# Five more staging buffers in the fifth expert's place, rounded rows made first, first output values written by GpSimd, and three sets of up banks in a vision transformer with experts

## The chip, the cores and the metric

The kernel runs on one core of a Trainium2 chip. The metric is device time in microseconds (us) of one execution. The kernel before took 323.0 us as the median of 3 runs (322.34 to 324.05). TensorE (PE), VectorE (DVE), ScalarE (ACT), GpSimd (POOL) and SyncE (SP) each run a program of their own in order and meet at semaphores; SP mostly issues transfers (DMA).

## The reference

32 images of 96x96x3 are cut into 36 patches each, which gives 1152 tokens of 256 numbers. One attention layer without softmax and one layer with experts follow, each behind a normalisation of the rows.

```python
h = patches @ W_proj.T + b_proj + pos_emb                 # 1152 x 256
x = layernorm(h)
s = q @ k.T                                               # 16 heads of 16, q and k from x
attn = where(causal, 1 + s + 0.5*s*s, 0)
h = h + (attn @ v / (attn.sum(-1) + 1e-6)) @ Wo.T
x = layernorm(h)
scores = softmax(x @ gate_w.T)                            # 8 experts, the best two kept
y = sum over e of comb[:, e] * ((silu(x @ w1[e]) * (x @ w3[e])) @ w2[e])     # 256 -> 704 -> 256
h = h + y + (silu(x @ sw1) * (x @ sw3)) @ sw2             # shared expert, 256 -> 384 -> 256
```

## The kernel before, in words

The 1152 tokens are 9 tiles of 128 rows. The work has five stages, one after the other.

*Patches and first normalisation.* SP loads the patches into `px`, which lies in the memory of the experts 4 and 5 (of 0 to 7); TensorE projects them (L909) and turns the normalised rows.

*Attention.* It goes in 11 groups of three images, with ACT squaring scores (L491) and DVE masking them (L652).

*Output projection and second normalisation.* For each tile T: TensorE projects (`oproj`, L1015), DVE adds to the residual (`ln_res`, L595), takes the statistics (L599, L603), ACT takes the root (`std_dev`, L464), DVE takes the reciprocal (L607) and writes the normalised row tile to `xh2` (`ln_apply`, L611). TensorE turns it (`x2t`, L1022), ACT evicts (`x2_ev`, L515), TensorE makes the routing logits (L1028). Aside, each row is split in a rounded 16-bit part, made by ACT (`x2_high`, L519), and a rest, made by GpSimd (L420); GpSimd's queue writes both to `x2d` in memory (L422), from where the rows are gathered later. ScalarE's order is `x2_ev(T-1)`, `std_dev(T+1)`, `x2_high(T-1)`, and GpSimd waits with L420 of tile T until `ln_apply` of tile T+1 is done.

*Routing and shared expert.* DVE chooses two experts for each token and builds tables that say which token stands in which slot of 25 blocks of 128 rows (L719 to L805). The tables `gate_b`, `rhs_b` and `hot_p` lie in the memory of the last expert; TensorE sums them up in 18 matmuls (`slot_table`, L1094). Beside it the shared expert runs, for each tile `s_up` (24 matmuls, L1039, into the banks `UP`), Silu on ACT (`g_act`, L537), the product on DVE (`g_mul`, L812), `s_down` (L1087) and the addition (`y_add`, L817). When a tile's addition is done, ACT's queue writes it out (`acc_init`, L542); the experts later add to it in memory.

*Experts.* For each block b: `up(b)` (24 matmuls), Silu and product, splitting in two 16-bit parts (L566, L863), a transposing DMA (`turn_hid`, L323), `down(b)`, weighting (`y_ev`, L856), and an indirect DMA that adds to the output (L444). `up(b)` needs the gathered rows (`gather`, L425) turned by a transposing DMA (`turn_x`, L304). TensorE's order is up(0), up(1), up(2), down(0), up(3), down(1) and so on.

*Weights of the experts.* They arrive as 48 chunks of 128x704 or 128x768 float32 numbers, six for each expert: 0 to 3 are the up weights, 4 and 5 the down weights. SP loads a chunk into a stage buffer (L246), ACT makes its rounded part (`chunk_hi`, L256), DVE the rest (`chunk_lo`, L262), which raises `w_lo` by one. A load waits until the chunk that had its stage buffer before has been converted. There are 16 stage buffers. Chunks are converted in order: 10 during attention, 18 beside the shared expert's tiles 2 to 8 (`IN_SHARED`), the rest beside the first blocks (`IN_BLOCK`). `STAGE_OF` gives each chunk's buffer, `LOADS_AT` says after which block SP issues the last loads. The order of the loads is the order of SP's program, so a transposing DMA stands behind all loads ahead of it.

## Time and profile before

| | |
|---|---|
| median of 3 runs | 323.0 us (322.34 to 324.05) |
| the profiled execution's own time | 324.55 us |
| its span, first to last instruction | 322.8 us |
| granted TensorE clock, mean | 0.974 |
| busy: PE, DVE, ACT, POOL | 87%, 62%, 43%, 30% |
| HBM read | 28.98 MB |

The span is what the engines' rows cover; the profiled execution took 1.75 us more than its span. Durations below come from this one execution. A busy share is an average over stages with different limits, so the stages are read one by one, through the order of time of each engine and the waits in brackets behind a row.

### The profile page before, as it was taken

What the parts mean: (1) busy time and instruction counts of PE and PEld (TensorE: products, weight loads), DVE (VectorE), ACT (ScalarE), POOL (GpSimd) and SP (SyncE); (2) the same over time, 40 slices, a digit from 0 to 9 for tenths busy, and PEclk for the clock granted to TensorE, in tenths of its full rate; (3) what the DMA queues carried; (4) which work ended last, traced back from release to release, by engine and by line L of the source; (5) the groups of instructions that cost most, each with busy time, mean ns of one, the idle gap of its engine ahead of it and who ended that gap; (6) DMA issues with size and microseconds to landing.
All of it is one profiled execution on the core that took longest, in us unless ns stands there. A gap on an engine that the chain in (4) does not pass through costs nothing.

```text
span 322.8 us, 7147 instructions
## 1 busy us (share of the span) xinstructions
PE 281.2 (87%) x2462; PEld 214.7 (67%) x2462; DVE 198.7 (62%) x439; ACT 137.9 (43%) x274; POOL 95.8 (30%) x156
## 2 busy tenths in 40 slices
PE   3979979999978786799977998699999999999970
PEld 1668868777766686699844665466767666676750
DVE  0287768898867858988878777344344434434430
ACT  0114279888823360056767555232322233232210
POOL 3790000000001560052101453434435354432331
PEclk9999999999979997999999999799999999999995
DMA  6990002325007421099999899766879788785631
GB/s 192 402 368 35 2 15 85 95 84 191 11 2 239 154 82 51 0 319 302 358 298 230 174 238 228 126 109 127 136 126 125 150 141 142 126 136 95 105 36 24
DMA packets 70050, 47.28 MB, mean 146 GB/s; under 512 B 50817, under 2 KB 62977, under 8 KB 69889
## 3 DMA queue, kind: packets, MB, share of 16 engines
q1 hardware_dynamic: 62672, 35.79, 44.8%
q0 software_dynamic: 5328, 8.00, 14.0%
q10 hardware_dynamic: 2016, 3.02, 2.7%
q8 instruction: 23, 0.38, 0.5%
q14 instruction: 11, 0.08, 0.1%
HBM read 28.98 MB, written 5.90 MB: 108 GB/s over the span
## 4 chain that ended last, share of the span: by engine, by line
PE 66%; DVE 15%; ACT 6%; DMA 6%; issue 3%; SPq 1%; POOLq 1%; ACTq 0%; DVEq 0%
PE bank L895 13%; PE bank L896 13%; PE bank L897 13%; PE bank L909 6%; PE bank L1039 4%; PE bank L970 3%; PE bank L1087 3%; PE bank L955 2%; PE bank L979 2%; DMA fw<-xh 2%; DMA experts<-in_w_proj 2%; DMA stage<-in_L_ffn_w 2%; DVE xh L611 1%; PE bank L1137 1%; PE bank L1136 1%
## 5 line engine op out<-in xcount | busy, mean ns | idle before, releaser
L895 PE MATMUL bank<-experts,fw 128*128 x200 | 63.1, 316 | 7.7 <-DVE experts L262 3.5
L444 POOL DMA_INDIRECT out<-fw,row_of x25 | 40.8, 1632 | 81.1 <-DVE fw L856 64.9
L897 PE MATMUL bank<-experts,fw 128*128 (+1 forms) x201 | 63.3, 315 | 0.0
L896 PE MATMUL bank<-experts,fw 128*128 x200 | 63.1, 315 | 0.0
L848 DVE SCALAR_TENSOR_TENSOR fw<-bank,fw 128x352 f32<-128x352 f32 x50 | 26.0, 524 | 54.4 <-ACT fw L559 54.4
L559 ACT ACTIVATE fw<-bank 128x352 f32<-128x352 f32 x50 | 22.9, 462 | 70.9 <-PE bank L897 70.8
L425 POOL DMA_INDIRECT xh<-x2d,row_of x25 | 26.6, 1064 | 49.0 <-DMA fw<-xh 23.3
L895 PE MATMUL bank<-experts,xa 128*128 x126 | 34.4, 273 | 1.7 <-DVE xa L879 1.7
L896 PE MATMUL bank<-experts,xa 128*128 x126 | 34.3, 273 | 0.0
L897 PE MATMUL bank<-experts,xa 128*128 x125 | 34.1, 273 | 0.0
L909 PE MATMUL bank<-experts 128*128 128x256 f32 x108 | 28.5, 417 | 5.6 <-DMA experts<-in_w_proj 5.6
L895 PEld LDWEIGHTS bank<-experts,fw 128*128 128x128 f16 x200 | 19.7, 99 | 18.4 <-issue 9.1
L420 POOL TENSOR_TENSOR experts<-xh,experts 128x256 f16<-128x256 f32 x9 | 6.1, 676 | 81.4 <-ACT experts L519 81.4
L909 PEld LDWEIGHTS bank<-experts 128*128 128x128 f32 x108 | 21.7, 209 | 10.0 <-issue 4.3
L1039 PE MATMUL bank<-xa,shared_w 128*128 128x128 f32 x216 | 27.5, 285 | 0.0
L1039 PEld LDWEIGHTS bank<-xa,shared_w 128*128 128x128 f32 x216 | 27.0, 201 | 0.5
L897 PEld LDWEIGHTS bank<-experts,fw 128*128 128x128 f16 (+1 forms) x201 | 19.8, 99 | 10.2
L896 PEld LDWEIGHTS bank<-experts,fw 128*128 128x128 f16 x200 | 19.7, 99 | 10.0 <-issue 0.2
L566 ACT ACTIVATE ob<-fw 128x704 f16<-128x704 f32 x24 | 19.0, 790 | 15.7 <-DVE fw L848 10.5
L652 DVE SCALAR_TENSOR_TENSOR experts<-experts,amask 108x432 f32<-108x432 f32 x44 | 24.4, 601 | 0.2
L491 ACT ACTIVATE experts<-bank,one 108x432 f32<-108x432 f32 x44 | 23.7, 626 | 0.5 <-PE bank L955 0.4
L863 DVE SCALAR_TENSOR_TENSOR ob<-fw,ob 128x640 f16<-128x640 f32 x24 | 19.6, 818 | 0.0
(180 smaller groups left out, 521.1 us busy)
## 6 DMA issues: line engine op xcount, KB each, us to landing
experts<-in_L_ffn_w SPq DMA_DIRECT2D x14, 352.0 KB, 4.9
stage<-in_L_ffn_w SPq DMA_DIRECT2D x9, 352.0 KB, 4.2
experts<-in_patches SPq DMA_DIRECT2D x7, 384.0 KB, 8.7
shared_w<-in_L_ffn_w SPq DMA_DIRECT2D x6, 352.0 KB, 5.4
stage<-in_L_ffn_w SPq DMA_DIRECT2D x5, 384.0 KB, 5.5
shared_w<-in_L_ffn_sw SPq DMA_DIRECT2D x3, 384.0 KB, 4.8
experts<-in_L_ffn_w SPq DMA_DIRECT2D x3, 384.0 KB, 6.2
x2d<-experts POOLq DMA_DIRECT2D x9, 128.0 KB, 2.0
```

The costliest lines, as they stand in the source:

```text
L425: pool.indirect_dma_start(xblk[:, b % AHEAD, :], None, x2d, bass.IndirectOffsetOnAxis(row_of[:, b:b + 1], 0)).then_inc(s(f"x_in{b % AHEAD} ...
L444: pool.indirect_dma_start(acc, bass.IndirectOffsetOnAxis(row_of[:, b - 2:b - 1], 0), ysb[:, b % 2, :], None, compute_op=ALU.add).then_inc( ...
L491: nc.scalar.activation(probs[0:GT, a, 4 * r:4 * r + 4, :], bank[2 + r][0:GT, 0:4 * GT].rearrange("p (h q) -> p h q", h=4), ACT.Square, bia ...
L559: nc.scalar.activation(gate[:, i * HALF:(i + 1) * HALF], bank[2 * i][:, 0:HALF], ACT.Silu, scale=1 / (XS * WS)).then_inc(s(f"ba{i}"), 1)
L652: v.scalar_tensor_tensor(pr, pr, 1.0, amask[0:GT, :].unsqueeze(1).to_broadcast([GT, 4, GT]), ALU.add, ALU.mult).then_inc(s("a_rdy"), 1)
L848: v.scalar_tensor_tensor(hid[:, i * HALF:(i + 1) * HALF], bank[2 * i + 1][:, 0:HALF], 1 / (XS * WS), gate[:, i * HALF:(i + 1) * HALF], ALU ...
L863: v.scalar_tensor_tensor(hl[:, b % 2, HID + HLAST:HL], hid[:, 0:HFULL], HS, hl[:, b % 2, 0:HFULL], ALU.mult, ALU.subtract).then_inc(s("bh_ ...
L895: t.matmul(psum, stat(0), lo, start=first, stop=False)
L896: t.matmul(psum, stat(0), hi, start=False, stop=False)
L897: return t.matmul(psum, stat(1), hi, start=False, stop=last)
L909: ins = t.matmul(bank[4 + T % 2][:, 0:D], px[:, T, k * P:(k + 1) * P], wproj_in[:, k * D:(k + 1) * D], start=k == 0, stop=k == PDC - 1)
L1039: ins = t.matmul(bank[UP[T % 2] + i][:, m * P:(m + 1) * P], shared_w[:, o:o + P], x2T[:, T, k, :], start=k == 0, stop=k == DC - 1)
```

## The change

1. There are 21 stage buffers: five more lie in the memory of expert 4, which is free once the patches have been projected. Chunks 10 to 14 are loaded into them at that point, ahead of chunks 3 to 9. The shared expert's weights are loaded before, with the first three chunks.
2. `gate_b` and `hot_p` move to the scratch memory `fw`, `rhs_b` to the memory of expert 5, so the five buffers in the last expert's memory need not wait for the tables. Chunks 15 to 40 are loaded in another order, and the loads of the last chunks (`LOADS_AT`) come after blocks 4 and 5.
3. ScalarE's order in the second normalisation is `x2_ev(T-1)`, `x2_high(T)`, `std_dev(T+1)`; GpSimd no longer waits for `ln_apply(T+1)`.
4. The first output values are written by GpSimd's queue, three tiles behind the first gathers and six before the third block, and no longer by ACT's.
5. `up(b)` waits for four of its expert's six chunks, `down(b)` for all six.
6. `s_up` has three sets of banks, `s_down` the banks 4 and 5. TensorE runs `s_up` of the tiles 2, 3 and 4 ahead of the table.
7. `IN_BLOCK` is (2,2,3,3,3,3,2,1,1).

```diff
-IN_BLOCK = (3, 3, 3, 3, 3, 3, 2)
-STAGES = 16
+IN_BLOCK = (2, 2, 3, 3, 3, 3, 2, 1, 1)
+STAGES = 21
...
-LOADS_AT = ((39, 40, 41), (), (42,), (43, 44, 45), (46, 47))
+LOADS_AT = ((), (), (), (), (44, 45, 46), (47,))
...
-        gate_b = later[:, 0:2 * TILES * (BLOCKS + 1)].rearrange("p (j b) -> p j b", j=2 * TILES)
...
+        fifth = experts[:, 4 * 2 * WEXP:5 * 2 * WEXP].bitcast(F32)
...
-        UP = (2, 0)
+        UP = (2, 0, 6)
...
+            if i == 4 * 6:
+                act.wait_ge(s("w_lo"), 15)
...
+        def down_bank(T):
+            return 5 if T >= 2 and T % 2 == 0 else 4
...
+            sp.wait_ge(s("h_mm"), TILES)
+            for i in range(10, 15):
+                load_chunk(sp, i)
+            for i in range(3, IN_ATTENTION):
+                load_chunk(sp, i)
...
-            for i in range(10, 36):
-                if i == 10:
+            for i in (15, 16, 17, 18, 19, 25, 27, 20, 21, 22, 23, 24, 26, *range(28, 41)):
+                if i == 15:
                     sp.wait_ge(s("o_mm"), GROUPS)
-                elif i == 17:
+                elif i == 20:
+                    sp.wait_ge(s("op_mm"), TILES)
+                elif i == 26:
                     sp.wait_ge(s("x2_out"), 16 * TILES)
                     sp.wait_ge(s("x2_f"), TILES)
-                elif i == 18:
-                    sp.wait_ge(s("table_mm"), 1)
-                elif i == 26:
+                elif i == 31:
                     turn_x(0)
                     turn_x(1)
...
             sp.wait_ge(s("y_mm"), TILES)
-            for i in range(36, 39):
+            for i in range(41, 44):
                 load_chunk(sp, i)
...
             for T in range(TILES):
-                pool.wait_ge(s("xh2_s"), min(T + 2, TILES))
                 pool.wait_ge(s("x2_hi"), T + 1)
...
+            def acc_init(T):
+                pool.wait_ge(s("y_add"), T + 1)
+                pool.dma_start(acc[tokens(T), :], hres[:, T, :]).then_inc(s("acc_init"), 16)
+            for T in range(3):
+                acc_init(T)
             for b in range(BLOCKS + 2):
+                if b == 2:
+                    for T in range(3, TILES):
+                        acc_init(T)
...
                 if T:
                     x2_ev(T - 1)
+                if T < TILES:
+                    x2_high(T)
                 if T + 1 < TILES:
                     std_dev(T + 1, "2", XS ** -2, eps_x[:, :])
-                if T:
-                    x2_high(T - 1)
...
             def s_down(T):
                 pe.wait_ge(s("g_mul"), T + 1)
-                if T >= 2:
+                if T == 1:
+                    pe.wait_ge(s("y_add"), 1)
+                elif T == 2:
+                    pe.wait_ge(s("row_s"), 1)
+                elif T >= 3:
                     pe.wait_ge(s("y_add"), T - 1)
...
-            for T in range(TILES):
+            s_up(2)
+            s_down(0)
+            s_up(3)
+            s_up(4)
+            slot_table()
+            for T in range(1, TILES):
                 s_down(T)
-                if T + 2 < TILES:
-                    s_up(T + 2)
-                if T == 1:
-                    slot_table()
+                if T + 4 < TILES:
+                    s_up(T + 4)
...
-                    pe.wait_ge(s("w_lo"), 6 * b + 6)
+                    pe.wait_ge(s("w_lo"), 6 * b + 4)
...
             def down(b):
                 e = expert_of(b)
+                if b < E:
+                    pe.wait_ge(s("w_lo"), 6 * b + 6)
```

On ScalarE, in the second normalisation, two tiles of the steady part stand in the program before as follows; `std` is the root, `xa<-bank` the eviction, `experts<-xh` the rounded row.

```order
L464 ACTIVATE std<-mv,eps_x 128x1 [waits ag2]
L519 ACTIVATE experts<-xh 128x256 [waits xh2_s]
L515 ACTIVATE xa<-bank 128x256 [waits x2_tr]
L464 ACTIVATE std<-mv,eps_x 128x1 [waits ag2]
L519 ACTIVATE experts<-xh 128x256 [waits xh2_s]
```

In the changed program the same place on ScalarE reads:

```order
L538 ACTIVATE xa<-bank 128x256 [waits x2_tr]
L542 ACTIVATE experts<-xh 128x256 [waits xh2_s]
L487 ACTIVATE std<-mv,eps_x 128x1 [waits ag2]
L538 ACTIVATE xa<-bank 128x256 [waits x2_tr]
L542 ACTIVATE experts<-xh 128x256 [waits xh2_s]
L487 ACTIVATE std<-mv,eps_x 128x1 [waits ag2]
```

The rounded row stood behind the root of two tiles later; now it stands ahead of the root of the next tile.

On TensorE, around the table, the program before has one `s_up` between two `s_down`, and the table behind the second pair; `x11` is a row that repeats.

```order
L1087 MATMUL bank<-shared_w,fw 128x256 [waits g_mul]
L1087 MATMUL bank<-shared_w,fw 128x256 x2
L1039 MATMUL bank<-xa,shared_w 128x128 [waits g_mul]
L1039 MATMUL bank<-xa,shared_w 128x128 x11
L1094 MATMUL bank<-experts 128x125 [waits hot_s]
L1094 MATMUL bank<-experts 128x125 x8
```

Now the same stretch of TensorE, from the first counting matmuls to the table:

```order
L1091 MATMUL bank<-sel,tri 128x72 [waits sel_s,consts]
L1092 MATMUL bank<-sel,ones 128x72
L1053 MATMUL bank<-xa,shared_w 128x128 x12
...
L1053 MATMUL bank<-xa,shared_w 128x128 [waits g_mul]
L1053 MATMUL bank<-xa,shared_w 128x128 x11
L1053 MATMUL bank<-xa,shared_w 128x128 [waits g_mul]
L1053 MATMUL bank<-xa,shared_w 128x128 x11
L1112 MATMUL bank<-experts,fw 128x125 [waits hot_s]
```

Three `s_up` stand ahead of the table with one `s_down` between them, so eight `s_down` and four `s_up` are left behind it instead of seven and five.

On SP's queue, at the start of the experts, before: the transposing DMA of block 2 follows three loads, and that of block 3 five more transfers.

```order
L246 DMA shared_w<-in_L_ffn_w 128x704 [waits y_mm]
L246 DMA shared_w<-in_L_ffn_w 128x704 x2
L304 DMA_TRANSPOSE fw<-xh 128x4x128 [waits x_in2,bg1]
L323 DMA_TRANSPOSE xa<-ob 128x11x128 [waits bh_lo]
L246 DMA stage<-in_L_ffn_w 128x704 [waits w_lo]
L246 DMA stage<-in_L_ffn_w 128x3x256 [waits w_lo]
L246 DMA xh<-in_L_ffn_w 128x2x256 [waits w_lo]
L246 DMA xh<-in_L_ffn_w 64x256 x2
L304 DMA_TRANSPOSE fw<-xh 128x4x128 [waits x_in3,bg1]
```

And now:

```order
L251 DMA stage<-in_L_ffn_w 128x704 [waits w_lo]
L251 DMA xh<-in_L_ffn_w 128x704 [waits w_lo]
L251 DMA stage<-in_L_ffn_w 128x3x256 [waits w_lo]
L251 DMA shared_w<-in_L_ffn_w 128x2x256 [waits y_mm]
L251 DMA shared_w<-in_L_ffn_w 64x256 x2
L251 DMA shared_w<-in_L_ffn_w 128x704 x2
L320 DMA_TRANSPOSE fw<-xh 128x4x128 [waits x_in2,bg1]
L339 DMA_TRANSPOSE xa<-ob 128x11x128 [waits bh_lo]
L320 DMA_TRANSPOSE fw<-xh 128x4x128 [waits x_in3,bg1]
```

The loads of chunks 38 to 43 now all stand ahead of the turn of block 2, the third of them behind the conversion of chunk 27, and none stand between it and the turn of block 3.

## Rows read from the trace of the kernel before

**Rows 1.** Stretches: length, busy PE, PEld, DVE, ACT, POOL, clock, DMA share, GB/s.
```profile
160.00:207.00 47.00, 39.32 (x265) 25.70 (x264) 34.86 (x58) 26.44 (x43) 15.79 (x11) 0.96 1.08 229
207.00:264.00 57.00, 57.00 (x415) 39.63 (x414) 24.04 (x50) 17.18 (x30) 23.17 (x19) 1.00 0.75 126
```

**Rows 2.** DVE in order of time, second normalisation: start, us, line, operation.
```profile
100.70 0.40 DVE L611 TENSOR_SCALAR xh<-hres,mv,rstd 128x256 f32<-128x256 f32 x1
...
102.42 0.83 DVE L611 TENSOR_SCALAR xh<-hres,mv,rstd 128x256 f32<-128x256 f32 x1
...
113.16 0.84 DVE L611 TENSOR_SCALAR xh<-hres,mv,rstd 128x256 f32<-128x256 f32 x1
```

**Rows 3.** POOL in order of time, same stretch; in brackets idle time before, releaser.
```profile
103.40 0.56 POOL L422 DMA_DIRECT2D x2d<-experts  x1 [0.30 <-POOL experts L420]
...
113.18 0.67 POOL L420 TENSOR_TENSOR experts<-xh,experts 128x256 f16<-128x256 f32 x1 [0.63 <-ACT experts L519]
```

**Rows 4.** ACT in order of time, end of that stretch and start of routing.
```profile
112.43 0.29 ACT L464 ACTIVATE std<-mv,eps_x 128x1 f32<-128x1 f32 x1 [1.28 <-DVE mv L603]
112.63 0.40 ACT L519 ACTIVATE experts<-xh 128x256 f16<-128x256 f32 x1
...
116.85 1.28 ACT L530 ACT_TABLE_LOAD   x1
118.15 0.26 ACT L530 ACTIVATE ob<-ob 128x72 f32<-128x72 f32 x1
```

**Rows 5.** PE in order of time, behind the table.
```profile
137.46 1.56 PE L1087 MATMUL bank<-shared_w,fw 128*128 128x256 f32 x6 [0.98 <-DVE fw L812]
138.86 2.84 PE L1039 MATMUL bank<-xa,shared_w 128*128 128x128 f32 x24
141.54 1.46 PE L1087 MATMUL bank<-shared_w,fw 128*128 128x256 f32 x6
```

**Rows 6.** DVE in order of time, the last tiles of the shared expert.
```profile
158.16 0.56 DVE L812 TENSOR_TENSOR fw<-bank,fw 128x384 f32<-128x384 f32 x1 [0.33 <-ACT fw L537]
...
160.78 1.69 DVE L262 SCALAR_TENSOR_TENSOR experts<-experts 128x704 f16<-128x704 f32 x2
```

**Rows 7.** The chain that ended last, in order of time: start, us, what.
```profile
163.94 6.58 DMA fw<-xh
...
176.54 1.20 issue
...
193.10 5.76 DMA stage<-in_L_ffn_w
```

**Rows 8.** PE in order of time: starts of up(0), up(1) and up(7).
```profile
160.17 0.31 PE L895 MATMUL bank<-experts,fw 128*128 x1
...
165.23 0.32 PE L895 MATMUL bank<-experts,fw 128*128 x1 [1.32 <-DVE fw L848]
...
204.36 0.47 PE L895 MATMUL bank<-experts,fw 128*128 x1 [3.53 <-DVE experts L262]
```

**Rows 9.** SP's queue in order of time: issue of transfers.
```profile
160.37 1.30 SPq L246 DMA_DIRECT2D shared_w<-in_L_ffn_w  x3
...
168.67 2.15 SPq L246 DMA_DIRECT2D stage<-in_L_ffn_w  x2
...
172.65 1.23 SPq L304 DMA_TRANSPOSE fw<-xh  x1
```

**Rows 10.** Stretches as in rows 1, around block 2 and in block 7.
```profile
164.00:166.00 2.00, 0.77 (x5) 0.43 (x6) 1.55 (x3) 1.33 (x4) 0.00 (x0) 1.00 1.04 377
...
204.00:206.00 2.00, 1.64 (x6) 0.96 (x7) 0.20 (x1) 0.00 (x0) 1.58 (x1) 0.50 0.98 182
206.00:208.00 2.00, 2.00 (x12) 1.17 (x10) 0.00 (x0) 0.34 (x1) 0.99 (x1) 0.74 0.77 109
```

**Rows 11.** Time to landing of the loads L246 issued from 40 to 80 us.
```profile
DMA to landing us min/median/max: 2.4/2.8/4.0
```

**Rows 12.** Time to landing of all loads to `stage` up to 210 us.
```profile
DMA to landing us min/median/max: 2.8/5.2/13.6
```

More of the change, by code:

```diff
@@ L223, in vit_moe @@
             shared_w[:, i * STAGE:(i + 1) * STAGE] for i in range(3)] + [
-            later[:, i * STAGE:(i + 1) * STAGE] for i in range(5)]
+            later[:, i * STAGE:(i + 1) * STAGE] for i in range(5)] + [
+            fifth[:, i * STAGE:(i + 1) * STAGE] for i in range(5)]
         assert 5 * STAGE <= WEXP and len(stages) == STAGES and len(STAGE_OF) == CHUNKS
@@ L292, in _ @@
                         sp.dma_start(hres[:, lo:hi, :], pos_rows[:, lo:hi, :]).then_inc(s(f"pos_in{i}"), 16)
-            for i in range(IN_ATTENTION):
+            for i in range(3):
                 load_chunk(sp, i)
@@ L866, in _ @@
                 mul(b)
[L867 removed]
+                if b < len(IN_BLOCK):
                     chunk_lo(dve, beside_block(b)[0])
@@ L1034, in s_up @@
                     i, m = part // SHC, part % SHC
[L1035 to L1036 removed]
+                    if T >= 3 and part == 0:
+                        pe.wait_ge(s("g_mul"), T - 2)
                     for k in range(DC):
                         o = (i * DC + k) * SHID + m * P
[L1039 removed]
+                        ins = t.matmul(bank[UP[T % 3] + i][:, m * P:(m + 1) * P], shared_w[:, o:o + P], x2T[:, T, k, :],
                                        start=k == 0, stop=k == DC - 1)
```

41 lines of the change are left out of this document (17 added, 24 removed).

## The prediction

> **What bounds the kernel now.** I read the stretches first, then the chain that ended last, then each engine in order of time around the places that the change touches. From 207 us on TensorE is busy without a gap, 57.00 of 57.00 us [rows 1]; nothing in the change touches a block behind the seventh, so what is won or lost ahead of 207 us goes into the time one to one. Ahead of it three things hold the end.
>
> In the second normalisation DVE's chain sets the pace. The reader is to see one instruction that has two durations: L611 takes 0.40 us for the second tile and 0.83 or 0.84 for six of the nine, from 102.42 to 113.16 [rows 2]. Each long one stands beside GpSimd's L420, as at 113.18, which starts 0.02 us later and takes 0.67 us [rows 3]. From 100.70 to 102.42, without such a meeting, a tile took 1.72 us; from 102.42 to 113.16 there are five steps, 2.15 each.
>
> In routing and shared expert TensorE waits for tables (0.98 us ahead of 137.46 is the last of these waits), and then is the engine that the experts wait for, with 1.40 us for `s_down` and 2.68 for `s_up`, by starts [rows 5]. DVE is nearly as full: it adds, multiplies and converts chunks, with 0.33 us of wait in a late tile [rows 6].
>
> In the first experts TensorE is busy 39.32 of 47.00 us [rows 1]. The gaps are 1.32 us ahead of up(1) and 3.53 ahead of up(7) [rows 8], 1.20 ahead of up(3), and one ahead of up(2) that ends when the turned rows have landed, 6.58 us behind 163.94 [rows 7].
>
> All times below are those of the trace before, so that each shift can be read there.
>
> **Second normalisation: -2.4 us.** `x2_high(T)` now stands ahead of the root of tile T+1. `ln_apply` ends 0.40 us behind its start, ACT begins some 0.03 later (my reading of the usual handover), needs 0.40 and finds 1.28 us of idle time ahead of the root [rows 4]. GpSimd follows 0.15 us later, the distance from ACT's end at 112.63 + 0.40 [rows 4] to L420 at 113.18, and needs 0.67 [rows 3]. That ends at 0.40 + 0.03 + 0.40 + 0.15 + 0.67 = 1.65 us, just ahead of the next `ln_apply` at 1.72. So the two no longer meet: six times 0.43 us is 2.6. TensorE has little slack in the last three tiles, where `s_up(0)` is spread over them; I take off 0.2. Bounds: 2.6, and nothing if the meeting only moves.
>
> The row shows the meeting as 0.43 us more on DVE. The Trainium skill, SBUF — State Buffer, section "Who interferes with whom", says that DVE in its two-port modes and GpSimd lock one shared port pair for a whole instruction, and that the first to start keeps the other out. By that rule GpSimd's descriptor work of L422, 1.95 to 2.51 us behind the start of one `ln_apply` and so 0.23 into the next, would wait for DVE's end, up to 0.17 us, push the next L420 into the next `ln_apply`, and the stage would win 1.6 instead of 2.6. I stay with the row.
>
> **Start of routing: -0.2 us.** The last `x2_high` no longer stands between the last eviction and the table load at 116.85 [rows 4], which can start 0.3 us earlier. The Exp at 118.15 is then released by DVE's difference, at about 117.9.
>
> **Table, banks and five early chunks: 0.** TensorE does three `s_up` and one `s_down` in the wait for the tables instead of two and two. DVE makes the tables without waiting for TensorE, so the rows of the slots are no earlier. Behind the table TensorE has eight `s_down` and four `s_up`, 8 x 1.35 + 4 x 2.68 = 21.5 us from 137.0 on, that is 158.5 at best. But the last `s_down` waits for the last `g_mul`, and DVE has 18 chunks, eight additions and six products left. Now DVE's last `g_mul` ends at 158.72 [rows 6]. Walking the new order by these durations (an addition waits for its `s_down`, then product, then three chunks of 0.85, half of the 1.69 for two) I get 158.65, so up(0) still begins at 160.0, against 160.17 now [rows 8]. The early chunks only free the transfer queue. Bounds: 0, and -1.7 if DVE were no limit.
>
> **First output values, split waits: 0.** Nine transfers move from ACT's queue to GpSimd's, 0.56 us each if like L422 [rows 3]. The first add into the output waits for them, but it comes only with block 0's result, behind down(0), which follows up(2) at 170.7, while the ninth addition stands ahead of block 0's product on DVE. If that cover were gone, nine times 0.56 plus 0.30, 7.7 us, would stand ahead of that add. What ACT gains: it no longer waits for the ninth addition ahead of its next conversion and Silu of block 0, so up(1) loses its gap of 1.32 [rows 8]. This is given back at once, since up(2) waits for something else. `up(b)` with four chunks: what up(7) needs (chunk 45) is the second chunk beside block 6, exactly the place where chunk 47 stood. No gain from the wait itself.
>
> **Start of the experts: +0.8 us.** This is the part that speaks against the change. `turn_x(2)` now stands behind the loads of chunks 38 to 43. The load of chunk 40 waits for the conversion of chunk 27, at 160.78 + 1.69 = 162.4 [rows 6]. It and the five transfers behind it need 0.43 us each [rows 9], so the turn is issued at 165.0 instead of 163.94. It lands when the loads ahead of it have landed. Seven chunks of 0.36 to 0.39 MB from 159.5 on and six writes of 0.13 MB are 3.4 MB, at 377 GB/s [rows 10] 9.0 us from 161.1, minus about 1 for the writes that fall in an earlier gap: 169.1. With 2 us for the turn itself up(2) starts at 171.2, against 170.7 now: +0.5. TensorE does up(0) and up(1) in 2 x 3.6 us and is done at 167.4; it is then idle for 3.8 us. After the 3.53 us ahead of up(7) the clock was at its lower level of 1.2 GHz, 0.50 from 204 to 206 and 0.74 in the mean from 206 to 208 [rows 10]: 2 x 0.50 + 2 x 0.26 = 1.5 us lost. I expect the same here: +1.5. And the 1.20 ahead of up(3) goes, as `turn_x(3)`, issued at 172.65 behind five transfers from 168.67 on [rows 9], has nothing ahead of it now: -1.2. Together +0.8. Bounds: the turn may land with the latency of the loads in an empty queue, -0.5 with no fall of the clock, which gives -1.7; or each of the six transfers takes 1.07 us as two do at 168.67 and the turn 6.58 more, 175.4, which gives +5.
>
> **Block 7: -2.85 us.** Chunk 44 has the place of chunk 46: its load stands behind `turn_hid(4)`, and ACT stops for it ahead of Silu of block 6. It was issued at 193.10 and took 5.76 us [rows 7], behind five other transfers. Now no load is issued from 165 to 192, so I take 2.8 to 4.0 [rows 11], and it is there in time. What stays is the chain from the end of up(6): Silu, product, rounding, rest, weighting and the conversion of chunk 45, 4.2 us, against 2.1 of `down(4)`; the gap is 2.2 instead of 3.53, -1.35. A gap of that length I expect not to lower the clock, as the one between 164 and 166, clock 1.00, did not [rows 10], -1.5. Bounds: -2.85, and 0 if the load still comes late.
>
> **Sum.** -2.4 - 0.2 + 0.8 - 2.85 = -4.65. The span of 322.8 becomes 318.15, the profiled execution's own 324.55 becomes 319.9. It lay 1.55 above the median of the runs, 323.0, which becomes 318.35; I say 318.4.
>
> **Rivals.**
> - *The clock stays up ahead of up(2)*: -1.5, 316.9. For it: the gap is near the one that brought it down. Chance 0.18.
> - *The meeting of L420 and L611 stays* (the margin is 0.07 us): +2.4, 320.8. Chance 0.12.
> - *Block 7 stays as it is*: chunk 44 lands late, +2.85, 321.2. For it: the load is still issued late, one block ahead of its use. Against it: the empty queue. Chance 0.11.
> - *The turn of block 2 comes at the far bound*, 175.4: +4.2, 322.6, no change. For it: TensorE already waits there, and the queue ahead of it is longer. Chance 0.05.
> - *Slower*: the same place, with the turn held as long as the slowest load to `stage`, 13.6 us [rows 12]: issued at 165.0, landed at 178.6, 7.4 us behind my 171.2, 325.8. It decides from a landing behind 177.5 on. Against it: at 377 GB/s that is 2.7 MB more than is queued. Chance 0.04.
> - The forecast: 0.50.
>
> **Range and chances.** A measurement tells 0.5% from no change, 1.6 us, so faster means below 321.4. The two cheap rivals end at 320.8 and 316.9, block 7's at the edge. Faster 0.85, same 0.10, slower 0.05. The range takes in 316.9 with part of the -1.7 of the banks at the low end, and block 7's rival at the high end: 315.6 to 321.7.
>
> **What would show it.** L611 at 0.40 us in all nine tiles and 1.72 us from tile to tile; the table load directly behind the last eviction; no gap ahead of up(1), one of 3 to 4 us ahead of up(2) with a half clock behind it; `turn_x(2)` issued about 1 us later behind up(0)'s start than now; no gap ahead of up(3); ACT no longer waiting for a load ahead of Silu of block 6, and about 2 us ahead of up(7) at the full clock. It would be wrong if L611 still took 0.83, if the first experts waited for turned rows beyond 5 us, or if a chunk's load were waited for beside the shared expert.

## Result: slower, by the turned rows of block 2

| | before | changed |
|---|---|---|
| median | 323.0 us (4 executions) | 326.1 us (324.1 to 328.7, 4 executions) |
| ratio, 95% interval | | 1.0087, 1.0045 to 1.0129 |
| the profiled execution's own time | 324.55 us | 325.18 us |
| its span | 322.8 us | 323.3 us |
| granted TensorE clock, mean | 0.974 | 0.970 |

A second measurement, the last experiment below, gave 325.6 against 322.1, ratio 1.0102 (1.0044 to 1.0159). The forecast was 318.4 us, at most 321.7; "slower" had a chance of 0.05. Ratios leave out executions more than 1.5% above the fastest of their kernel, so they can differ by some tenths of a per cent from the quotient of two medians.

The stretches of the changed kernel, with the columns of [rows 1], show where to look. TensorE is as full as before from 207 us on, and less full ahead of it, with a mean clock of 0.89 in place of 0.96:

```profile
160.00:207.00 47.00, 37.48 (x249) 24.70 (x247) 30.13 (x51) 23.56 (x38) 16.43 (x10) 0.89 0.89 195
207.00:264.00 57.00, 57.00 (x415) 39.47 (x413) 25.77 (x52) 18.04 (x32) 25.73 (x20) 1.00 0.87 135
```

**The second normalisation** does what was forecast. DVE of the changed kernel in order of time, to be read against [rows 2]; L625 is now `ln_apply`:

```profile
100.68 0.40 DVE L625 TENSOR_SCALAR xh<-hres,mv,rstd 128x256 f32<-128x256 f32 x1
102.40 0.40 DVE L625 TENSOR_SCALAR xh<-hres,mv,rstd 128x256 f32<-128x256 f32 x1
104.12 0.40 DVE L625 TENSOR_SCALAR xh<-hres,mv,rstd 128x256 f32<-128x256 f32 x1
```

and GpSimd beside it, where L435 is the rest of the rounded row and L437 its write [rows 3]:

```profile
103.34 0.67 POOL L435 TENSOR_TENSOR experts<-xh,experts 128x256 f16<-128x256 f32 x1 [0.20 <-ACT experts L542]
104.30 0.56 POOL L437 DMA_DIRECT2D x2d<-experts  x1 [0.30 <-POOL experts L435]
```

L435 ends at 104.01, and the next L625 starts at 104.12. Each tile takes 1.72 us instead of 2.15.

**Beside the table** a loss stands that the forecast did not have. TensorE in order of time: L1112 is the table, L1105 `s_down`, L1053 `s_up`.

```profile
128.72 0.69 PE L1112 MATMUL bank<-experts,fw 128*128 128x125 bf16 x9 [1.04 <-DVE fw L802]
131.23 0.69 PE L1112 MATMUL bank<-experts,fw 128*128 128x125 bf16 x9 [1.82 <-DVE fw L802]
132.53 2.39 PE L1105 MATMUL bank<-shared_w,fw 128*128 128x256 f32 x6 [0.61 <-DVE hres L831]
134.72 3.68 PE L1053 MATMUL bank<-xa,shared_w 128*128 128x128 f32 x24
138.24 1.46 PE L1105 MATMUL bank<-shared_w,fw 128*128 128x256 f32 x6
```

The waits in brackets add up to 3.47 us, and the next two groups take 6.07 us; the later ones show 1.46 and 2.84, 4.30 together. The clock fell to its lower level of 1.2 GHz (stretches of TensorE alone; the third number from the end is the clock):

```profile
132.00:134.00 2.00, 1.47 (x5) 0.76 0.00 0
134.00:136.00 2.00, 2.00 (x10) 0.50 0.00 0
136.00:138.00 2.00, 2.00 (x17) 0.88 0.24 70
```

**The start of the experts** is where the time goes. SyncE's queue in order of time, L251 being a chunk's load, L320 the turn of a block's rows and L339 that of the hidden values [rows 9]:

```profile
117.34 0.35 SPq L251 DMA_DIRECT2D xh<-in_L_ffn_w  x1
145.43 3.03 SPq L251 DMA_DIRECT2D experts<-in_L_ffn_w  x5
...
159.44 0.38 SPq L251 DMA_DIRECT2D stage<-in_L_ffn_w  x1
159.86 3.79 SPq L251 DMA_DIRECT2D shared_w<-in_L_ffn_w  x5
163.75 1.24 SPq L320 DMA_TRANSPOSE fw<-xh  x1
165.04 5.96 SPq L339 DMA_TRANSPOSE xa<-ob  x1
```

No load is issued for 28 us, then 16 chunks in 18.3 us, and the turn of block 2 stands at their end. The chain that ended last, in order of time [rows 7]:

```profile
163.75 8.00 DMA fw<-xh
171.76 0.21 issue
171.96 0.47 PE bank L909
```

and TensorE's own row for it, at the start of up(2), beside that of up(7) [rows 8]:

```profile
171.96 0.47 PE L909 MATMUL bank<-experts,fw 128*128 x1 [7.30 <-DMA fw<-xh]
...
205.24 0.32 PE L909 MATMUL bank<-experts,fw 128*128 x1 [2.22 <-DVE experts L269]
```

This gap of 7.30 us is the largest single loss; experiment 12 shows what it decides. Behind it the clock is down, as the number ahead of the last two shows in these stretches of TensorE; the last two are the share of time that the transfer engines are busy, and GB/s:

```profile
166.00:170.00 4.00, 0.00 (x0) 0.65 1.54 296
170.00:174.00 4.00, 2.04 (x8) 0.50 0.77 150
174.00:178.00 4.00, 4.00 (x17) 0.57 0.46 109
```

**The ledger**, changed minus before, from rows of the two profiled executions.

| | before | changed | difference |
|---|---|---|---|
| `row_of` ready | 137.97 | 133.41 | -4.56 |
| from there to the start of up(0) | 22.20 | 23.93 | +1.73 |
| from there to the landing of the turn | 10.35 | 14.41 | +4.06 |
| up(2), from its start to the Silu of its second half | 3.79 | 6.46 | +2.67 |
| from there to the start of up(3) | 3.23 | 1.86 | -1.37 |
| from there to the start of up(8), with block 7 in it | 33.57 | 30.78 | -2.79 |

Of the first line 1.74 us lie ahead of the second normalisation: its first residual addition (`ln_res`) starts at 92.43 against 94.17. 0.36 of this stood at 89.5 us already; the other 1.4 is no effect of the change, as TensorE's clock fell at 91 us in the one execution and not in the other. The second Silu of the last block is at 307.23 against 307.48, and behind it the changed kernel took 0.7 us longer.

### The profile page after: what moved, and what is told of

Read it like the earlier page. It is cut to its first block, busy times and chain, and to the rows that moved or that the text cites. A ratio compares the mean times of both kernels' runs of the same rounds, so it can differ in the third digit from the quotient of the medians.

```text
span 323.3 us, 7142 instructions
## 1 busy us (share of the span) xinstructions
PE 281.1 (87%) x2462; PEld 214.4 (66%) x2462; DVE 195.3 (60%) x439; ACT 138.7 (43%) x274; POOL 103.5 (32%) x165
## 4 chain that ended last, share of the span: by engine, by line
PE 73%; DVE 12%; DMA 5%; ACT 4%; issue 3%; POOLq 1%; SPq 0%; DVEq 0%; ACTq 0%
PE bank L909 15%; PE bank L910 15%; PE bank L911 15%; PE bank L923 7%; PE bank L1053 4%; PE bank L984 3%; PE bank L1105 3%; DMA fw<-xh 2%; PE bank L969 2%; DMA experts<-in_patches 2%; PE bank L993 2%; DVE experts L269 2%; PE bank L1029 2%; PE bank L1160 2%; PE bank L1159 2%
## 5 line engine op out<-in xcount | busy, mean ns | idle before, releaser
L909 PE MATMUL bank<-experts,fw 128*128 x200 | 63.8, 319 | 9.5 <-DMA fw<-xh 7.3
L467 POOL DMA_INDIRECT out<-fw,row_of x25 | 41.5, 1661 | 77.0 <-DVE fw L870 52.1
L910 PE MATMUL bank<-experts,fw 128*128 x200 | 63.7, 318 | 0.0
L440 POOL DMA_INDIRECT xh<-x2d,row_of x25 | 28.7, 1147 | 50.5 <-DMA fw<-xh 22.6
L923 PE MATMUL bank<-experts 128*128 128x256 f32 x108 | 29.2, 425 | 5.3 <-DMA experts<-in_patches 5.2
L435 POOL TENSOR_TENSOR experts<-xh,experts 128x256 f16<-128x256 f32 x9 | 6.0, 668 | 75.1 <-ACT experts L542 75.1
L1053 PE MATMUL bank<-xa,shared_w 128*128 128x128 f32 x216 | 27.0, 283 | 0.0
L1053 PEld LDWEIGHTS bank<-xa,shared_w 128*128 128x128 f32 x216 | 26.3, 198 | 0.4
L580 ACT ACTIVATE ob<-fw 128x704 f16<-128x704 f32 x24 | 19.0, 790 | 15.5 <-DVE fw L862 10.3
L269 DVE SCALAR_TENSOR_TENSOR experts<-experts 128x704 f16<-128x704 f32 (+1 forms) x25 | 21.8, 909 | 0.0
```

Source lines behind the costliest of these rows:

```text
L269: nc.vector.scalar_tensor_tensor(expert_at(i // 6, 1, off, size), staged(i)[:, 0:size], WS, expert_at(i // 6, 0, off, size), ALU.mult, ALU ...
L440: pool.indirect_dma_start(xblk[:, b % AHEAD, :], None, x2d, bass.IndirectOffsetOnAxis(row_of[:, b:b + 1], 0)).then_inc(s(f"x_in{b % AHEAD} ...
L467: pool.indirect_dma_start(acc, bass.IndirectOffsetOnAxis(row_of[:, b - 2:b - 1], 0), ysb[:, b % 2, :], None, compute_op=ALU.add).then_inc( ...
L909: t.matmul(psum, stat(0), lo, start=first, stop=False)
L910: t.matmul(psum, stat(0), hi, start=False, stop=False)
L923: ins = t.matmul(bank[4 + T % 2][:, 0:D], px[:, T, k * P:(k + 1) * P], wproj_in[:, k * D:(k + 1) * D], start=k == 0, stop=k == PDC - 1)
```

## Experiments

Each ran beside the kernel before on one chip; ratios are to that kernel, with 95% intervals. Medians of different sets are compared through the ratios. The first four ran together.

**1. Three loads fewer ahead of the turn** (changed kernel).

```diff
-LOADS_AT = ((), (), (), (), (44, 45, 46), (47,))
+LOADS_AT = ((), (41, 42, 43), (), (), (44, 45, 46), (47,))
...
-            for i in range(41, 44):
-                load_chunk(sp, i)
```

> The changed kernel with one edit: the loads of chunks 41 to 43 come after block 1 instead of ahead of the turn of block 2. Theory Q (the queue): the turn of block 2 lands late because loads stand ahead of it in SP's queue and in the transfer queue, 41 to 43 took 3.79 us to issue and are 1.1 MB. It expects the gap ahead of up(2), 7.30 us, to fall to 3 to 4 us and the half clock behind it (up(2) took 6.5 us instead of 3.6) to go in most runs: 326.1 - 4 - 2.9 = 319.2 us. Theory W (the writes): GpSimd's six output writes, issued between 156 and 160.6 us, fill the same transfer engines; it expects the gap to fall by 1 to 1.5 us alone: 324 to 325.

Measured: 324.0 us, 1.0035 (1.0002 to 1.0068). The turn is issued 2.2 us earlier, at 161.51, and still needs 8.1 us; the gap ahead of up(2) is 4.84 us. So the loads delay the turn, but these three are not the whole of it. The time alone would have fitted theory W as well; experiment 2 decides between the two.

**2. The first output values from ACT's queue again** (changed kernel, part 4 undone).

```diff
 # GpSimd
-            for T in range(3):
-                acc_init(T)
 # ScalarE, beside tile T
+                if T >= 2:
+                    acc_init(T - 2)
...
```

> The changed kernel with one part undone: the first output values are written by ACT's queue, tile by tile as in the kernel before. Theory W expects the gap ahead of up(2) to fall from 7.3 to about 4 us: 322 to 323. Theory Q expects it to stay at 6 us or more, up(1) to be late by 1.3 us again, which the gap hides: within 1 us of the changed kernel, 325 to 327.

Measured: 325.25 us, 1.0058 (1.0023 to 1.0093). Up(2) waits 4.96 us, with 0.90 ahead of up(1) again, and starts 15.0 us behind the start of the last `s_down` (173.40 - 158.39) instead of 16.0 (171.96 - 155.94). The writes have at most that one microsecond in it and are not the cause.

**3. The new normalisation order alone** (kernel before, part 3 done).

```diff
-                pool.wait_ge(s("xh2_s"), min(T + 2, TILES))
...
+                if T < TILES:
+                    x2_high(T)
                 if T + 1 < TILES:
                     std_dev(T + 1, "2", XS ** -2, eps_x[:, :])
-                if T:
-                    x2_high(T - 1)
```

> The kernel before with one part of the change alone: rounded rows made first, GpSimd without its wait. Theory: DVE's L611 falls from 0.83 to 0.40 us in six tiles and all behind it moves up by 2.8 us, nothing gives it back: 323.0 - 2.8 = 320.2 us. Rival: the loads beside the shared expert are paced by the transfers (332 GB/s from 138 to 160 us), so that up(0) comes earlier but up(2) waits for its turned rows by as much more: 323.

Measured: 320.9 us, 0.9924 (0.9890 to 0.9958). That is -2.5 us, where the forecast's first two steps add up to -2.6. This part of the change is better alone than the whole.

**4. The old banks and their order** (changed kernel, part 6 undone).

```diff
-        UP = (2, 0, 6)
+        UP = (2, 0)
...
-            return 5 if T >= 2 and T % 2 == 0 else 4
+            return 4 + 2 * (T % 2)
...
-            s_up(2)
-            s_down(0)
-            s_up(3)
-            s_up(4)
-            slot_table()
-            for T in range(1, TILES):
+            for T in range(TILES):
                 s_down(T)
-                if T + 4 < TILES:
-                    s_up(T + 4)
+                if T + 2 < TILES:
+                    s_up(T + 2)
+                if T == 1:
+                    slot_table()
```

> The changed kernel with the banks and TensorE's order beside the table as before. Theory H: the half clock from 133 to 137.3 us, behind 1.04, 1.82 and 0.61 us of wait around the table, made the first s_down and s_up slow and cost 1.7 us up to up(0), because three s_up ahead of the table leave TensorE idle there; with the old order this half clock goes: about 324.4 with the rest as in the changed kernel. Rival: the order makes no difference to the start of up(0), since DVE is the limit: 326.

Measured: 324.7 us, 1.0017 (0.9980 to 1.0054), and 6.86 us ahead of up(2). The loss at up(2) does not come from the banks. The clock fell behind the table here too (the first `s_down` behind it took 2.83 us), so it is not the banks' order alone that brings it down. The ratio lies 0.7% below the changed kernel's 1.0087, nearer to theory H than to its rival, and the profile does not show why: from `row_of` to up(0) it has 23.87 us against 23.93, and its execution, 326.26 us, was one of the slowest of the ten. What the banks' order is worth stays open.

The next four ran together.

**5. Nine loads moved behind the turn** (changed kernel).

```diff
-LOADS_AT = ((), (), (), (), (44, 45, 46), (47,))
+LOADS_AT = ((), (35, 36, 37), (38, 39, 40), (41, 42, 43), (44, 45, 46), (47,))
...
-            for i in (15, 16, 17, 18, 19, 25, 27, 20, 21, 22, 23, 24, 26, *range(28, 41)):
+            for i in (15, 16, 17, 18, 19, 25, 27, 20, 21, 22, 23, 24, 26, *range(28, 35)):
...
-            for i in range(41, 44):
-                load_chunk(sp, i)
```

> The changed kernel with the loads of chunks 35 to 43 moved behind the turned rows of block 2: 35 to 37 behind turn_hid(1), 38 to 40 behind turn_hid(2), 41 to 43 behind turn_hid(3). Nothing else is changed. Theory (backlog): the turn of block 2 lands 8.0 us behind its issue because the transfers of eight or nine chunks issued just ahead of it are still on their way. Moving three of them took the gap ahead of up(2) from 7.30 to 4.84 us; with nine gone the turn should land some 2 to 3 us behind its issue, be issued at about 160, and the gap ahead of up(2) should be 0 to 1.5 us with no half clock, so about 5.5 to 6.5 us against the changed kernel: about 320. Rival (the turn is slow by itself, or by the gathered rows and the output writes): it still takes 6 to 8 us from issue to landing, the gap ahead of up(2) stays at 3 to 5 us, and the time is that of the run with three loads moved, about 324.

Measured: 323.3 us, 1.0040 (1.0003 to 1.0078). TensorE in order of time, at the starts of up(2) and up(7):

```profile
165.62 0.32 PE L907 MATMUL bank<-experts,fw 128*128 x1 [0.88 <-DVE fw L860]
...
201.43 0.32 PE L907 MATMUL bank<-experts,fw 128*128 x1 [3.82 <-DVE experts L269]
```

The theory held at its place: up(2) starts 6.3 us earlier and no longer waits for a transfer. But the expected 320 did not come. Loads stand ahead of five later turns now, one after the other; the blocks between wait 1.35, 0.49 and 0.92 us. The load of chunk 44 is issued at 190.13, after those of 41 to 43 from 183.44 on, and takes 5.9 us: ScalarE waits 3.99 us for it, up to 196.07. So up(7) waits 3.82 us and is only 3.8 us earlier.

**6. Extra matmuls beside the table** (changed kernel), to keep the clock up.

```diff
+                        for _ in range(12 if j == 0 else 13):
+                            t.matmul(bank[0][:, SHID:SHID + P], shared_w[:, 0:P], x2T[:, 0, 0, :], start=True, stop=True)
...
-            s_up(4)
+            s_up(4, range(5))
             slot_table()
+            s_up(4, (5,))
```

> The changed kernel with 25 extra matmuls of 128 x 128 (about 0.11 us each) that write into columns of bank 0 that nobody reads: 12 ahead of the first half of the slot table, 13 ahead of its second half, where TensorE waits for DVE for 1.04 and 1.82 us; the last sixth of s_up(4) follows the table. Theory (clock): the waits beside the table let the clock fall, and s_down(1) and s_up(5), 2.39 and 3.68 us instead of 1.4 and 2.8, push everything behind them by about 1.8 us; with the filler they take 1.4 and 2.8, up(0) starts some 1.7 us earlier, and the median falls by 1 to 1.7 us to about 324.5 (the gap ahead of up(2) takes some of it back, since loads set it). Rival (DVE is the limit beside the shared expert anyway): the clock stays up but up(0) starts at 157.3 as before, no change: 326.

Measured: 326.7 us, 1.0140 (1.0076 to 1.0205). The clock stayed at 1.00 beside the table, but each extra matmul took 0.22 us instead of the 0.11 that I had read: the profile has two records for each fp32 matmul, so an `s_up`, which I had called 24 matmuls, is 12. The filler outlasted DVE, and DVE waited 1.09 us for the table. It says nothing on the clock's price.

**7. Both edits.**

> The changed kernel with both of the edits before: nine loads behind the turned rows of block 2, and the 25 extra matmuls beside the table. If both theories hold the gains add up: 5.5 to 6.5 and 1.5 us, about 318.5. If the gap ahead of up(2) is set by the turned rows still, the filler adds nothing to the run with the late loads alone.

Measured: 325.6 us, 1.0122 (1.0067 to 1.0177). It has the same fault of the filler, so the sum of the two gains is not tested. The gap ahead of up(2) is 0.88 us here too.

**8. Before, with the new normalisation and later loads.**

```diff
-LOADS_AT = ((39, 40, 41), (), (42,), (43, 44, 45), (46, 47))
+LOADS_AT = ((36, 37, 38), (39, 40, 41), (42,), (43, 44, 45, 46), (47,))
...
-            for i in range(36, 39):
-                load_chunk(sp, i)
```

> The kernel before with the new order of the second normalisation (rounded rows first, no wait for the root of the next tile on GpSimd), and with the loads of chunks 36 to 38 behind turn_hid(0), 39 to 41 behind turn_hid(1), and 46 one block earlier. Of the change's other parts it has nothing. Theory (backlog): the new order alone measured 320.9, with a gap of 2.40 us ahead of up(2) and of 2.78 ahead of up(7); with three loads fewer ahead of the turn the first falls to 0 to 1, and the second to about 2.2, so 318 to 319. Rival (these gaps are covered again by the next wait): 320.5 to 321.

Measured: 320.4 us, 0.9948 (0.9909 to 0.9986). Against experiment 3 the gap ahead of up(2) fell from 2.40 to 0.47 us, the one ahead of up(7) from 2.78 to 2.29, and yet the time is no better. Other blocks wait 0.63 and 1.50 us now, but that is not where it went: from the start of up(0) to the second Silu of the last block it is 144.92 us (304.42 - 159.50), against 147.47 (303.50 - 156.03) in experiment 3. In the profiled execution the gain is lost ahead of up(0). TensorE in order of time, the first `s_down` behind the table:

```profile
134.30 2.93 PE L1084 MATMUL bank<-shared_w,fw 128*128 128x256 f32 x6 [0.55 <-DVE fw L809]
```

Here the clock fell behind the table, with the old order of the banks, and from `row_of` to up(0) it is 24.69 us against 22.20 in experiment 3, where it had fallen ahead of the table. So the later loads do save time behind up(0). The time is near the rival's, but not for its reason.

The next four ran together.

**9. The filler, fitted**: 6 and 8 extra matmuls instead of 12 and 13; the last sixth of `s_up(4)` stands behind the table as in experiment 6.

> The changed kernel with the extra matmuls again, but fitted to the waits: in the first try each of them took 0.22 us instead of 0.11, so 25 of them took 5.6 us, outlasted DVE's table work and held row_of by 1.1 us. Now 6 ahead of the first half of the table and 8 ahead of the second, 3.1 us in all for waits of 1.49 and 1.82 us. Theory (the half clock beside the table costs time): PEclk stays 1.00 from 126 to 140, s_down(1) 1.4 and s_up(5) 2.8, row_of not later than in the changed kernel, up(0) 1 to 1.7 us earlier against row_of; median about 325, 1 us below the changed kernel. Rival (DVE, which works through the shared expert with chunks, takes it back): same start of up(0) against row_of, 326.

Measured: 323.9 us, 1.0020 (0.9983 to 1.0056). TensorE in order of time, the same groups as in the result's fence on the table (L1114 the table, L1112 the filler):

```profile
128.47 0.69 PE L1114 MATMUL bank<-experts,fw 128*128 128x125 bf16 x9 [0.15 <-DVE fw L802]
129.00 2.00 PE L1112 MATMUL bank<-xa,shared_w 128*128 128x128 f32 x16
130.98 0.69 PE L1114 MATMUL bank<-experts,fw 128*128 128x125 bf16 x9
131.50 0.66 PE L1053 MATMUL bank<-xa,shared_w 128*128 128x128 f32 x4
132.28 1.53 PE L1105 MATMUL bank<-shared_w,fw 128*128 128x256 f32 x6
133.65 2.84 PE L1053 MATMUL bank<-xa,shared_w 128*128 128x128 f32 x24
```

and the stretch of TensorE in which the changed kernel had a clock of 0.50:

```profile
134.00:136.00 2.00, 2.00 (x21) 1.00 0.07 16
```

The clock stays at its upper level, 2.4 GHz. From `row_of` to the last `s_down` it is now 154.03 - 133.16 = 20.87 us, against 155.94 - 133.41 = 22.53. The fall of the clock beside the table costs 1.66 us on the path, and useless work takes it back. Experiment 10 bears this out: it has the same order and the same waits without a filler, its clock happened to stay up, and from `row_of` to up(0) it has 22.26 us, against 22.27 here and 23.93 in the changed kernel.

**10. All but the plan of chunks**: the changed kernel with the stages, the tables' places, the loads and `IN_BLOCK` of before. The split wait of part 5 is undone with them. It keeps parts 3, 4 and 6.

```diff
-IN_BLOCK = (2, 2, 3, 3, 3, 3, 2, 1, 1)
-STAGES = 21
+IN_BLOCK = (3, 3, 3, 3, 3, 3, 2)
+STAGES = 16
...
-LOADS_AT = ((), (), (), (), (44, 45, 46), (47,))
+LOADS_AT = ((39, 40, 41), (), (42,), (43, 44, 45), (46, 47))
...
```

> The changed kernel without the new plan of chunks: the stages, the tables' memory, the order of the loads, the chunks beside each tile and block and the split wait are those of the kernel before. It has the new order of the second normalisation, the first output writes from GpSimd and the three sets of banks. Theory (the loss sits in the plan: up(2) waits for a turn behind the loads): turn_x(2) lands 6 to 7 us behind its issue as before, gap ahead of up(2) 2 to 4 us, up(7) waits 2.8 us or more; about 320.5, like the new normalisation alone. Rival (the banks or the GpSimd writes cost as much as the plan): 323 to 325.

Measured: 321.0 us, 0.9911 (0.9873 to 0.9949), with 2.25 us ahead of up(2) and 2.28 ahead of up(7), where I had expected 2.8 or more. Against the changed kernel's 1.0087 this is 1.8%, 5.7 us: the loss sits in the plan of chunks, and what is left of the change is as good as experiment 3. In this execution TensorE waited the same 1.04, 1.82 and 0.62 us beside the table, and the clock stayed at 1.00. That is 1.67 us of the difference between the two profiles, and not the plan's; behind the start of up(0), up to the second Silu of the last block, it is 145.11 us against 149.89, 4.8 less.

**11. Experiment 8 with the output writes on GpSimd's queue.**

> The kernel of the last set that starts from the one before (new order of the second normalisation, loads of 36 to 41 one block later, 46 one block earlier, 320.4) and in addition the first output writes from GpSimd's queue. That run had 1.31 us of wait ahead of up(1), behind DVE's product, since ACT waits for the ninth addition ahead of its writes and the Silu of block 0. Theory: the gap goes, and as up(2) no longer waits for its turn, nothing takes it back: 319 to 319.5. Rival: another wait (up(5) or up(7), 1.50 and 2.29 us) grows by the same amount, 320.4.

Measured: 321.25 us, 0.9920 (0.9885 to 0.9955). The gap ahead of up(1) is gone, and up(2) waits 1.66 us instead of 0.47. From the start of up(0) to the second Silu of the last block it is 145.17 us against 144.92 in experiment 8, so in the profile the gain was given back, as the rival said. The ratios, 0.9920 and 0.9948, are too near each other to tell.

**12. Six loads moved behind the turn** (changed kernel).

```diff
-LOADS_AT = ((), (), (), (), (44, 45, 46), (47,))
+LOADS_AT = ((), (38, 39, 40), (41, 42, 43), (), (44, 45, 46), (47,))
...
-            for i in (15, 16, 17, 18, 19, 25, 27, 20, 21, 22, 23, 24, 26, *range(28, 41)):
+            for i in (15, 16, 17, 18, 19, 25, 27, 20, 21, 22, 23, 24, 26, *range(28, 38)):
...
-            for i in range(41, 44):
-                load_chunk(sp, i)
```

> The changed kernel with the loads of chunks 38 to 40 behind turn_hid(1) and 41 to 43 behind turn_hid(2): six loads fewer ahead of the turn of block 2, where the runs with three and nine fewer had gaps of 4.84 and about 0.9 us ahead of up(2) against 7.30. If each load ahead of the turn costs about 0.8 us, the gap is 2 to 3 us, and the later turns have fewer loads beside them than with nine moved (there up(7) waited 3.82 us, and 323.3 was the median). Theory (backlog): 322 to 323. Rival (what is won at up(2) is lost at the later turns, however it is shared out): 323.5 to 324.

Measured: 320.3 us, 0.9873 (0.9832 to 0.9914; by the medians of all executions 0.989), better than either theory had it. The chain that ended last, in order of time:

```profile
161.22 4.52 DMA fw<-xh
165.74 0.20 issue
```

TensorE in order of time, at up(2) and up(7):

```profile
165.94 0.32 PE L907 MATMUL bank<-experts,fw 128*128 x1 [1.23 <-DMA fw<-xh]
...
198.30 0.32 PE L907 MATMUL bank<-experts,fw 128*128 x1 [2.22 <-DVE experts L269]
```

All else being as in the changed kernel (`row_of` 133.46 against 133.41, up(0) within 0.1 us), up(2) starts 6.0 us earlier, up(7) 6.9 and the last Silu 7.1. Moving six loads turned 0.9% slower into 1.3% faster. The turn is issued at 161.22 here and at 161.23 with nine loads moved, so the last three bring its issue no further forward.

The last three ran together, on what was still open.

**13. Six loads moved, and the fitted filler.**

> The changed kernel with six loads moved (38 to 40 behind turn_hid(1), 41 to 43 behind turn_hid(2), 320.3 in the last set) and with the 14 extra matmuls of the short filler beside the table. The short filler alone brought the last s_down from 22.53 to 20.87 us behind row_of. Theory (the clock loss beside the table is on the path of the experts): up(0) starts 1.6 us earlier, up(2) too as its turn lands in time, median 318.5 to 319. Rival (the turn of block 2, paced by the loads of the queue, comes no earlier): up(2) starts at the same time behind row_of, 320.3.

Measured: 318.4 us, 0.9868 (0.9811 to 0.9926). The last `s_down` starts 20.91 us behind `row_of` instead of 22.53, and the last Silu stands at 298.43, 1.7 us ahead of experiment 12. The ratios of the two, 0.9868 and 0.9873, are too near for their intervals to tell whether the time has any of it. No version that was run has a lower ratio.

**14. The six loads from ScalarE's queue** (changed kernel).

```diff
-            for i in (15, 16, 17, 18, 19, 25, 27, 20, 21, 22, 23, 24, 26, *range(28, 41)):
+            for i in (15, 16, 17, 18, 19, 25, 27, 20, 21, 22, 23, 24, 26, *range(28, 38)):
...
-            for i in range(41, 44):
-                load_chunk(sp, i)
 # ScalarE, ahead of the Silu of block 0; chunk 40 follows it
+            act.wait_ge(s("y_mm"), TILES)
+            for i in (41, 42, 43, 38, 39):
+                load_chunk(act, i)
```

> The changed kernel with the same six loads (chunks 38 to 43) issued from ScalarE's queue in place of SyncE's, between 157 and 161 us, while turn_x(2) is issued from SyncE's queue at about 161. Theory A (order within the queue: the turn waits until the loads ahead of it in its own queue have landed): it lands 4 to 5 us behind its issue, gap ahead of up(2) 1 to 2 us as with the six loads moved, 320.5 to 321.5. Theory B (all queues share the transfer engines, so the bytes ahead of it count wherever they were issued): it lands 7 to 9 us behind its issue, gap ahead of up(2) 5 us or more, 324 or more.

Measured: 326.3 us, 1.0133 (1.0069 to 1.0197). The turn in SyncE's queue, now with no one of the six ahead of it there, and GpSimd's gather that waits for its landing:

```profile
163.13 1.29 SPq L320 DMA_TRANSPOSE fw<-xh  x1
...
173.70 1.58 POOL L438 DMA_INDIRECT xh<-x2d,row_of  x1 [11.14 <-DMA fw<-xh]
```

The gather starts 10.6 us behind the turn's issue. In experiment 12 it started 0.26 us behind the landing; with that the turn needed 10.3 us, more than the 8.0 in one queue, and landed 14.1 us behind the start of up(0), against 14.4 in the changed kernel. Theory B holds: what counts is all that is on its way, whoever issued it. Two of the loads were issued at 163.56 and 164.17, behind the turn. The comparison is not clean in one point: ScalarE spent 159.50 to 164.6 on issuing, so Silu of block 0 came late and up(1) waited 2.35 us; up(2) then waited 2.92 instead of the 5 that theory B expected. That does not touch the turn's own 10.3. The Trainium skill, DMA: Bandwidth & Descriptors, section "Issuing engines are not separate DMA queues", says that DMAs started by different engines run on the same 16 DMA engines and interleave; this run agrees.

**15. The changed kernel again.**

> The changed kernel as it is, on the chip of this set. It measured 326.1 beside 323.0 for the kernel before, with four executions; its parts add up to 2.3 us of loss. Theory: 325 to 326 here, 1.006 to 1.010 of the kernel before. If it is within 0.5 of 323.5, the loss of the first measurement was in part chance.

Measured: 325.6 us, 1.0102 (1.0044 to 1.0159), with 7.62 us ahead of up(2), 2.24 us for the `s_down` behind the table, and 2.22 ahead of up(7). The loss is no chance.

## Why the prediction was wrong

**Second normalisation, -2.4, and start of routing, -0.2: right.** All L625 take 0.40 or 0.41 us, the pitch is 1.72, and experiment 3 measured -2.5. Against the weighed rule on shared ports: the write L437, issued from 104.30 to 104.86, lies beside the L625 at 104.12 to 104.52, and neither is longer or later for it.

**Table, banks and early chunks, 0: wrong by 1.7.** It was the walk by full-clock durations that failed. I counted `s_down` and `s_up` behind the table at 1.35 and 2.68 us, though the same walk leaves TensorE three waits, 3.47 us in all, directly ahead. In the kernel before, the clock was down from 124 to 128 us (0.78 and 0.50), where TensorE still had DVE's tables to wait for, and that was free; in the changed kernel it fell behind the table, where it is not. Experiment 9, which fills the waits, shows that the fall is the cause, and its size. What moved the fall is not shown: the three `s_up` in a row are not needed for it, as it fell there in the old order too, in the profiles of experiments 4, 8 and 11. Up(0) nevertheless came about where it was forecast, 2.8 us earlier, but only by luck: the profiled execution had gained 1.4 us at 91 us.

**First output values, split waits, 0: right.** The gap ahead of up(1) went and was given back. Experiment 2, with the writes back on ACT's queue, stands at 1.0058, inside the interval of the changed kernel. The split waits were never run alone; they went only together with the plan, in experiment 10.

**Start of the experts, +0.8: this is the step that failed.** Its parts, in the forecast and as measured: the start of up(2), counted from that of up(0), 11.2 us against 14.6 (171.96 - 157.34); the gap ahead of up(2) 3.8 against 7.30; the price of the clock behind it 1.5 against 2.7; the gap ahead of up(3) gone, as forecast. From the start of up(0) to the second Silu of up(2) it is 178.42 - 157.34 = 21.1 us, against 174.52 - 160.17 = 14.35 before. The mechanism was named, and its far bound, 175.4 in before's time and so 15.2 behind up(0), was nearer than the value that I took; I gave that case 0.05.

Two terms were mis-sized. The issue of the turn was put 5.0 us behind the start of up(0) and came 6.4 behind it: the last five transfers took 3.79 us to issue, 0.76 each and not 0.43. The larger one is the landing, 6.1 us behind the issue in the forecast (169.1 and 2 us for the turn, from 165.0), and 8.0 as measured: the 3.4 MB "from 161.1 on". I began to count at 159.5, with an empty queue, and it was full. In the kernel before, the loads issued from 156.6 to 161.3 us landed 6.2 to 7.9 us later, and the turn itself took 6.58 [rows 7], of which the sum allowed it 2. In the changed kernel the engines are at their limit right through:

```profile
158.00:161.00 3.00, 3.00 (x22) 1.97 (x21) 2.27 (x4) 0.46 (x1) 1.24 (x3) 1.00 1.06 361
161.00:164.00 3.00, 3.00 (x22) 1.97 (x21) 2.39 (x5) 2.29 (x4) 0.00 (x0) 1.00 1.02 404
164.00:167.00 3.00, 0.66 (x5) 0.20 (x2) 2.94 (x6) 2.41 (x5) 0.00 (x0) 1.00 1.08 377
167.00:169.00 2.00, 0.00 (x0) 0.00 (x0) 1.33 (x2) 0.90 (x2) 0.00 (x0) 0.55 1.06 320
```

Of these stretches, in the columns of [rows 1], the last number is GB/s: 361 x 3 + 404 x 3 + 377 x 3 + 320 x 2 make 4.1 MB from 158 to 169. A sum by difference would have done better. Before, the turn stood behind chunk 38, now behind chunk 43: five chunks of 0.36 to 0.39 MB, 1.9 MB in all, are 5.0 us more at 377 GB/s. Measured +4.1. The dose says the same: with none, three, six and nine loads moved the turn landed 14.4, 12.0, 8.4 and about 7.0 us behind the start of up(0), 1.0 us for each of the first six.

The other half of the error is behind it. "The early chunks only free the transfer queue" stood at 0 in the forecast, and an empty queue at 159.5 with it. SyncE had no free stage from 117.7 to 145.43, so the queue's freedom went unused, and 16 chunks were pressed into 18 us just ahead of the turn, while `row_of` and up(0) had moved 4.6 and 2.8 us earlier. A free queue is no gain while the loads wait for stages.

**Block 7, -2.85: right.** Up(7) waits 2.22 us at the full clock, as forecast, ACT no longer waits for a load ahead of Silu of block 6, and the stretch from the start of up(3) to that of up(8) is 2.8 us shorter.

## What to carry over

Ahead of a transfer that an engine waits for, count what is on its way already: the landing time of its neighbours in the trace before is that backlog, and each transfer that a change puts ahead of it adds its bytes at the full rate, from whichever queue. A load that is not needed for three blocks belongs behind the transposing DMA that is needed in one; but make the same count for each later transfer that they then stand ahead of, since nine moved gained less than six. And where the clock falls, ask which engine is waited for in that stretch: in the kernel before, TensorE's slow matmuls ended in a wait for DVE, in the changed kernel they cost the path 1.7 us. Compare two profiles stage by stage before you call a gain lost: in experiment 8 it had been made, and lost again elsewhere.

## What had not been expected of the hardware

- The clock can fall in one execution and not in another with the same rows around it. At 88 to 95 us TensorE ran at its lower level in nine of the 17 profiled executions, whatever had been changed; the first `ln_res` then mostly starts at 93.3 to 94.4 us instead of 92.4 to 92.8. Beside the table the same waits of 3.5 us brought the clock down in the changed kernel both times, and in experiments 1, 5, 12 and 14, and not in experiment 10. A single profile is uncertain by such a 1.4 or 1.7 us.
- Some 2 us ahead of the landing of the turn, the transfer engines of the changed kernel show this, in the columns of [rows 1]:

```profile
169.00:170.00 1.00, 0.00 (x0) 0.00 (x0) 0.00 (x0) 0.00 (x0) 0.00 (x0) 0.50 2.91 187
```

a busy share of 2.91 at half of the usual rate. Why the share exceeds one so far is open, and so is whether a transposing DMA behind a full queue has a cost of its own.
- Useless matmuls paid: 14 of them, 3.1 us of TensorE's time beside the table, saved 1.66 us of the path.
